# A transformer layer on one core: the first head group's transfers on three engines, and small reorderings of TensorE's, ScalarE's and VectorE's work

## The diff under test

It does five things. The first head group's 24 transfers, 12 each on SP and ScalarE before, are issued by SP (10), ScalarE (8) and GpSimd (6, on a semaphore of their own). In the first 24 steps TensorE turns probabilities before it weighs. The second transpose N goes ahead of the last of a step's three pieces. One tanh and swish of the gate (chunk 4) goes to the beginning of its step. In the second stage the third product lags three tiles behind instead of two with four buffers instead of three, the results' work moves by one tile, and the last tiles of the last two products are done in two halves of 256 tokens, with two third products between the halves of the very last.

```diff
@@ -50,6 +50,7 @@
 EARLY = (("P", 0), ("N", 0))
+MIDDLE = ("N",)
 LAG_NORM, LAG_TURN, LAG_WEIGH = 2, 3, 4
@@ -59,7 +60,8 @@
 GLU_UNITS = 16
-SILU_STEP = {0: (0, 1), 1: (2, 3), 3: (4, 5), 4: (6, 7)}
+SILU_STEP = {0: (0, 1), 1: (2, 3), 3: (5,), 4: (6, 7)}
+SILU_EARLY = {3: (4,)}
 GATE_EARLY = {1: (0,), 4: (4, 5), 5: (6,)}
@@ -90,13 +92,16 @@
 NOP = 3
-NH2 = 3
+NH2 = 4
+LAG_THIRD = 3
...
 W_AHEAD = 9
+
+HALVED = (TILES * PAIRS - QK - 1, TILES * PAIRS - 1)
 WO_STEP = 6
@@ -326,6 +331,7 @@
         ps_y = (banks[3:5], banks[5:7])
+        ps_half = (ps_tile[QK - 1], ps_y[0][0])
@@ -379,27 +385,27 @@
-            return 64 * (g // NQK + 1) + (20 * 16 if g % NQK == 0 else 0)
-
-        def first_group_high(eng, r):
-
-            for j in range(2):
+            return 64 * (g // NQK + 1) + (14 * 16 if g % NQK == 0 else 0)
+
+        def first_group_high(eng, r, js, landed):
+
+            for j in js:
                 at = HALF * (r + 2 * j)
...
                 q, k = qk_hi[at:at + HALF].bitcast(F32), qk_hi[64 + at:64 + at + HALF].bitcast(F32)
-                eng.dma_start(qk_s[0][lo:lo + 16, 0, j].bitcast(F32), q).then_inc(qk_in[0], 16)
-                eng.dma_start(qk_s[0][lo + 16:lo + 32, 0, j].bitcast(F32), q).then_inc(qk_in[0], 16)
-                eng.dma_start(qk_s[0][lo:lo + 16, 1, j].bitcast(F32), k).then_inc(qk_in[0], 16)
-                eng.dma_start(qk_s[0][lo + 32:lo + 48, 1, j].bitcast(F32), k).then_inc(qk_in[0], 16)
-
-        def first_group_low(eng, r):
-
-            for j in range(2):
+                eng.dma_start(qk_s[0][lo:lo + 16, 0, j].bitcast(F32), q).then_inc(landed, 16)
+                eng.dma_start(qk_s[0][lo + 16:lo + 32, 0, j].bitcast(F32), q).then_inc(landed, 16)
+                eng.dma_start(qk_s[0][lo:lo + 16, 1, j].bitcast(F32), k).then_inc(landed, 16)
+                eng.dma_start(qk_s[0][lo + 32:lo + 48, 1, j].bitcast(F32), k).then_inc(landed, 16)
+
+        def first_group_low(eng, r, js, landed):
+
+            for j in js:
                 at = HALF * (r + 2 * j)
                 lo = SLOT * r
-                eng.dma_start(qk_s[0][lo + 32:lo + 48, 0, j].bitcast(F32), qk_lo[at:at + HALF].bitcast(F32)).then_inc(qk_in[0], 16)
+                eng.dma_start(qk_s[0][lo + 32:lo + 48, 0, j].bitcast(F32), qk_lo[at:at + HALF].bitcast(F32)).then_inc(landed, 16)
                 eng.dma_start(qk_s[0][lo + 16:lo + 32, 1, j].bitcast(F32),
-                              qk_lo[64 + at:64 + at + HALF].bitcast(F32)).then_inc(qk_in[0], 16)
+                              qk_lo[64 + at:64 + at + HALF].bitcast(F32)).then_inc(landed, 16)
@@ -560,9 +566,9 @@
             sp.wait_ge(qk_high, 1)
-            first_group_high(sp, 0)
+            first_group_high(sp, 0, (0, 1), qk_in[0])
             sp.wait_ge(qk_low, 1)
-            first_group_low(sp, 0)
+            first_group_low(sp, 0, (0,), qk_in[0])
             sp.wait_ge(first_done, 6)
@@ -658,10 +664,10 @@
                     load_x1(2 * p)
-                if t == 26:
+                if t == 27:
                     results(2 * p)
                     load_x1(2 * p + 1)
-                if t == 6 and p > 0:
+                if t == 7 and p > 0:
                     results(2 * p - 1)
@@ -747,6 +753,8 @@
                     pe.wait_ge(qk_in[g % NQK], qk_count(g))
+                if T == 0:
+                    pe.wait_ge(first_in, 16 * 6)
                 k0 = max(i - 1, 0) * P
@@ -876,18 +884,26 @@
                     scores(T)
-                if LAG_WEIGH <= T < STEPS * NB + LAG_WEIGH:
+                b, f = divmod(T - FFN_AT, STEPS)
+                if LAG_WEIGH <= T < STEPS * NB + LAG_WEIGH and b >= 0:
                     weigh_behind(T - LAG_WEIGH)
...
                     prob_transpose(T - LAG_TURN)
+                if LAG_WEIGH <= T and b < 0:
+                    weigh_behind(T - LAG_WEIGH)
                 for use in misc_uses(T, True):
                     misc(*use)
-                b, f = divmod(T - FFN_AT, STEPS)
-                if 0 <= b < NB:
-                    for q in range(STEP_PIECES * f, STEP_PIECES * f + STEP_PIECES):
-                        piece(b, q)
-                for use in misc_uses(T, False):
-                    misc(*use)
+                late = misc_uses(T, False)
+                for i in range(STEP_PIECES):
+                    if i == STEP_PIECES - 1 and 0 <= b < NB:
+                        for use in late:
+                            if use[0] in MIDDLE:
+                                misc(*use)
+                    if 0 <= b < NB:
+                        piece(b, STEP_PIECES * f + i)
+                for use in late:
+                    if not (0 <= b < NB and use[0] in MIDDLE):
+                        misc(*use)
@@ -895,6 +911,8 @@
                 for t in range(NT):
+                    if U == ROWS * PAIRS - 1 and t == 2:
+                        pe.wait_ge(h2_split, U + 2)
                     if u % KH == 0 and t % 2 == 0:
@@ -924,6 +942,30 @@
                     pe.wait_ge(c_ready, 12 * p + QK * (o - 5) + m + 1)
+
+            def halved_tile(G):
+
+                p, t = divmod(G, TILES)
+                o = t // QK
+                w = wc_hi_lo[G % NW]
+                pe.wait_ge(wc_in[G % NW], 16 * (G // NW + 1))
+                tile_free(p, o, QK - 1)
+                if o == 5:
+                    pe.wait_ge(y_sum, 2 * (NB - 2) + 1)
+                for half in range(2):
+                    tok = HALVES[half]
+                    for kk in range(QK):
+                        at = slice(kk * P, (kk + 1) * P)
+                        for n, (wt, a) in enumerate(passes(w[:, 0, at], w[:, 1, at],
+                                                           op_hi[(PRODUCTS * p + o) % NOP][:, kk, tok],
+                                                           op_lo[(PRODUCTS * p + o) % NOP][:, kk, tok])):
+                            mm = pe.matmul(ps_half[half][:, tok], wt, a, start=(o == 5 and kk == 0 and n == 0),
+                                           stop=(kk == QK - 1 and n == 2), skip_group_check=True)
+                    if o == 6 and half == 0:
+                        mm.then_inc(h2_mm, 1)
+                        third(ROWS * PAIRS - 4)
+                        third(ROWS * PAIRS - 3)
+                mm.then_inc(h2_mm, 1)
@@ -951,13 +993,16 @@
             for G in range(TILES * PAIRS):
-                tile(G)
+                if G in HALVED:
+                    halved_tile(G)
+                else:
+                    tile(G)
                 if G == 2:
                     pe.wait_ge(w3_split, 1)
-                if G - 2 in units:
-                    third(units[G - 2])
-            for G in range(TILES * PAIRS - 2, TILES * PAIRS):
-                third(units[G])
+                if G - LAG_THIRD in units and G < TILES * PAIRS - 1:
+                    third(units[G - LAG_THIRD])
+            third(ROWS * PAIRS - 2)
+            third(ROWS * PAIRS - 1)
@@ -1102,6 +1147,16 @@
                 m = u if u < KH else (QK + u - KH if u < KH + QK else u - KH - QK)
+                if U == ROWS * PAIRS - 1:
+                    for half in range(2):
+                        tok = HALVES[half]
+                        act.wait_ge(c_ready, 12 * PAIRS + half)
+                        act.activation(h2_s[U % NH2][:, tok], h2_s[U % NH2][:, tok], ACT.Gelu,
+                                       scale=sh2_s[:, m:m + 1]).then_inc(h2_ready, 1)
+                        act.wait_ge(h2_ready, U + 1 + half)
+                        act.wait_ge(w3_done, U - NH2 + 1)
+                        act.activation(h2_hi[U % NH2][:, tok], h2_s[U % NH2][:, tok], ACT.Copy).then_inc(h2_hi_ready, 1)
+                    return
                 act.wait_ge(c_ready, 12 * p + u - QK + 1)
@@ -1115,9 +1170,10 @@
             act.wait_ge(qk_high, 1)
-            first_group_high(act, 1)
+            first_group_high(act, 1, (0,), qk_in[0])
             act.wait_ge(qk_low, 1)
-            first_group_low(act, 1)
+            first_group_low(act, 0, (1,), qk_in[0])
+            first_group_low(act, 1, (0,), qk_in[0])
             qk_top(0, 1)
@@ -1130,6 +1186,9 @@
                     bx_top(a, 1)
+                if b is not None:
+                    for m in SILU_EARLY.get(f, ()):
+                        gate_tanh(b, m)
                 if T < STEPS * NB and T % NT:
@@ -1378,6 +1437,9 @@
                     bx_low(a, 1)
+                if b is not None:
+                    for m in SILU_EARLY.get(f, ()):
+                        swish(b, m)
                 if T < STEPS * NB:
@@ -1437,6 +1499,24 @@
                 dve.wait_ge(h2_mm, G + 1)
+                if G in HALVED:
+                    U = ROWS * p + t - 12
+                    dve.wait_ge(u3_ready, QK * p + m + 1)
+                    dve.wait_ge(h2_split, U - NH2 + 1)
+                    for half in range(2):
+                        tok = HALVES[half]
+                        if half == 1 and o == 6:
```

(53 more changed lines are left out.)

## The computation

```python
def attn(x, Wqkv, Wout):            # x: 8 x 512 x 256, 16 heads of 16
    q, k, v = split_heads(x @ Wqkv)
    q, k = rope(q), rope(k)
    s = q @ k.T / 4                  # a token sees itself and the 127 before it
    w = softmax(where(allowed, s, -inf))
    return merge_heads(w @ v) @ Wout

def ffn(x):                          # 256 -> 1024 -> 1024 -> 1024 -> 256
    h = silu(x @ w1.T * s1) * (x @ w2.T * s2)
    h = gelu(h @ h1.T * sh1)
    h = gelu(h @ h2.T * sh2)
    return h @ w3.T * s3

x = layernorm(x + attn(x))
x = layernorm(x + ffn(x))
```

## The kernel as it stood

| | |
|---|---|
| time before, median of 3 runs | 1330.14 us (1329.58 to 1330.65) |
| profiled execution, its own time | 1330.4 us |
| its span | 1328.5 us |
| TensorE busy | 1254.5 us (94%) |
| VectorE busy | 805.8 us (61%) |
| ScalarE busy | 647.4 us (49%) |
| GpSimd (POOL) busy | 535.9 us (40%) |
| mean granted TensorE clock | 0.971 |

### Its profile

How to read it: one execution, slowest core, us unless ns; L and a number is a source line. 1 busy time by engine, 2 the same in 40 slices (tenths; PEclk the granted TensorE clock), 3 DMA queues, 4 the chain that set the end, 5 groups by cost and what they waited for, 6 DMA issues and landing times.

```text
span 1328.5 us, 21477 instructions
## 1 busy us (share of the span) xinstructions
PE 1254.5 (94%) x7116; PEld 988.9 (74%) x7116; DVE 805.8 (61%) x1495; ACT 647.4 (49%) x1855; POOL 535.9 (40%) x549
## 2 busy tenths in 40 slices
PE   5678989999999999999999999999999999999997
PEld 3446667777777777777777777788888888788886
DVE  4777745764764765675675672318767557557554
ACT  3664654644554554454464452247484274364332
POOL 2553664543452352353254471229644114104201
PEclk7768999999999999999999999999999999999999
DMA  5873599587579579578569977788795574574531
GB/s 140 253 207 80 180 283 317 175 253 251 190 215 297 171 201 314 175 202 298 189 193 303 326 248 246 278 302 306 267 388 177 192 265 162 184 276 159 160 109 48
DMA packets 111133, 298.31 MB, mean 225 GB/s; under 512 B 13552, under 2 KB 22384, under 8 KB 110896
## 3 DMA queue, kind: packets, MB, share of 16 engines
q1 hardware_dynamic: 110736, 296.55, 68.6%
q10 hardware_dynamic: 288, 0.39, 0.2%
HBM read 206.72 MB, written 81.00 MB: 217 GB/s over the span
## 4 chain that ended last, share of the span: by engine, by line
PE 76%; DVE 7%; issue 5%; POOL 4%; ACT 3%; DMA 3%; SPq 2%; DVEq 0%; ACTq 0%; POOLq 0%
PE bank L846 36%; PE bank L945 17%; PE bank L903 5%; PE bank L770 4%; PE bank L783 4%; PE bank L756 3%; PE bank L681 3%; PE bank L701 2%; DVE op_lo L1315 1%; PE bank L690 1%; POOL r L1576 1%; DMA ring_raw<-in_wffn 1%; DVE h_lo L1457 1%; ACT prob L995 1%; POOL r L1581 1%
## 5 line engine op out<-in xcount | busy, mean ns | idle before, releaser
L945 PE MATMUL bank<-op_hi,wc 128*128 128x512 f32 x896 | 286.8, 390 | 0.0
L1546 POOL TENSOR_TENSOR prob<-prob,inv 128x512 f32<-128x512 f32 x128 | 133.1, 1041 | 205.2 <-DVE inv L1243 205.2
L846 PE MATMUL bank<-h_hi,ring_hi 128*128 128x512 f32 x512 | 206.5, 403 | 5.2 <-POOL ring_lo L1519 4.7
L846 PE MATMUL bank<-h_hi,ring_lo 128*128 128x512 f32 x512 | 200.8, 392 | 0.0
L846 PE MATMUL bank<-h_lo,ring_hi 128*128 128x512 f32 x512 | 199.9, 390 | 0.0
L995 ACT ACTIVATE prob<-merged_s,low 128x128 f32<-128x128 f32 x512 | 198.3, 397 | 0.6 <-PE bank L770 0.5
L945 PEld LDWEIGHTS bank<-op_hi,wc 128*128 128x128 f32 x896 | 168.5, 188 | 33.9
L985 ACT ACTIVATE merged_s<-bank 128x256 f32<-128x256 f32 x192 | 63.1, 381 | 267.0 <-PE bank L756 266.7
L945 PE MATMUL bank<-op_lo,wc 128*128 128x512 f32 x448 | 175.0, 391 | 0.0
L1315 DVE TENSOR_TENSOR op_lo<-r,op_hi 128x512 fp32r<-128x512 f32 x112 | 97.0, 870 | 61.2 <-ACT op_hi L1074 60.9
L1219 DVE COPY_PREDICATED merged_s<-take_s,bank 128x256 f32<-128x256 uint8 x192 | 74.0, 439 | 95.8 <-ACT merged_s L985 94.6
(11 more groups left out here) (127 smaller groups left out, 2562.2 us busy)
## 6 DMA issues: line engine op xcount, KB each, us to landing
ring_hi<-w_hi_d SPq DMA_DIRECT2D x84, 512.0 KB, 5.4
ring_lo<-w_lo_d SPq DMA_DIRECT2D x84, 512.0 KB, 6.5
wc<-wc_d SPq DMA_DIRECT2D x84, 512.0 KB, 3.6
qk_s<-qk_d SPq DMA_DIRECT2D x124, 192.0 KB, 5.1
h_d<-h_s SPq DMA_DIRECT2D x64, 256.0 KB, 5.2
r<-h_d SPq DMA_DIRECT2D x64, 256.0 KB, 5.9
qk_d<-qk_hi SPq DMA_DIRECT2D x28, 512.0 KB, 6.6
wc_d<-wc SPq DMA_DIRECT2D x28, 512.0 KB, 6.1
```

The source lines that it names most:

```text
L846: mm = pe.matmul(acc[:, :], w, a, start=(first and n == 0), stop=(last and n == 2))
L945: mm = pe.matmul(ps_tile[m][:, :], wt, a, start=(o in OPENS and kk == 0 and n == 0), stop=(kk == QK - 1 and n == 2), skip_group_check=True)
L1546: pool.tensor_tensor(p[:], p[:], inv[T % 2][:].unsqueeze(2).broadcast_to([P, GH, P]), ALU.mult).then_inc(prob_ready, 1)
```

## Timing with the edit

New time over old: 0.9835, so faster.

The kernel takes 1308.42 us (1306.23 to 1310.69) against 1330.39 us before on the same chip: a ratio of 0.9835, with a 95% interval of 0.9817 to 0.9854, which is 22 us less. The profiled execution after took 1310.69 us with a span of 1308.9 us, against 1328.5 us; its mean granted TensorE clock is 0.972, against 0.971.

The account below looks back on a forecast made before the run. TensorE, busy 94% of the span, was taken to bound nearly the whole kernel, so only its holes could be won: 5 + 5 + 2 + 7 + 1.5 = 20.5 us, less 2.5 us given back, gives 1312 us, range 1305 to 1322.

Parts of the forecast that it names:

- The second product's lag: Last product, second stage: a lag of three tiles with four buffers wins about 7 of 7.8 us waiting for h2_lo.
- the forecast that these win little: Halved last tiles of the last products: they keep the work of the tail and win little.
- Early tanh and swish: Gating at the GLU: an early tanh and swish wins about 5 us of 7.8 us of waits for swish.
- The strongest way to the other side: Early tanh and swish delay scores' copy and merge 0.6 us in eight blocks, POOL issues late: 1335 us; slower given 0.02.
- Second turn: Second turn moved ahead of a block's last piece: wins 2 of the 3.8 us of waiting at bx_lo.
- The turning ahead of the weighing: First 24 steps: VectorE starts its next masks some 1.08 us sooner; half of 10.7 us of mask waits counted, 5 us.
- the first head group's transfers: Kernel start: with ten transfers on SP instead of twelve, at about 0.7 us each, about 1.5 us go.
- The give-back: Across the kernel: 2.5 us of the summed gains lost where a released step meets its next wait.

## Review

### Why the prediction came true, and where its terms did not

The main cause of the 22 us is that TensorE no longer waits in two places of the pipeline of steps and in one of the second stage: by the profiles the pipeline became 10.2 us shorter (785.2 to 775.0 us) and the second stage 9.4 us (407.5 to 398.1 us), while the start and the tail kept their length. Put alone on the kernel before, the second stage's part (the lag of three tiles with four buffers, the halved tiles and the moved results) won 10.8 us (interval 8 to 13), the early tanh and swish 6.1 us (4 to 8), and the second turn ahead of the last piece 4.7 us (2 to 7). The two parts at the start together won 1.5 us (0 to 3). The four add up to 23 us.

- **The second product's lag, forecast at 7 us of 7.8 us of waiting for h2_lo: right in kind, too small.** All seven waits for the split h2 went. In the profiles a wait costs more than its row: a 512-column matmul's row lasts 0.39 us, but the next matmul of a stream starts 0.23 us after it, so by that count a broken stream loses 0.16 us beside the gap that the profile shows. 7.8 + 7 x 0.16 is 8.9 us, an estimate, against 9.4 us measured in the stage. The tail behind the last product keeps its 9.9 us, and the seven waits all lay ahead of the halved tiles, so the forecast that these win little held. The Trainium skill, "TensorE: Matmul & The Clock Gate", section "Step-by-step: what each phase is for", says that back to back the drain of one matmul overlaps the fill of the next, and that one standing alone pays for it; the trace is in line with it, with 0.39 us against 0.23 us, though the end of a matmul's row is modelled by the profile.
- **Early tanh and swish, forecast at 5 us of 7.8 us: too small.** The waits for swish went whole, and in the run with this part alone the pipeline became 8.4 us shorter. The strongest way to the other side, that VectorE's and ScalarE's earlier work would hold up the scores, did not show: no wait for merged scores appeared in the pipeline.
- **Second turn, forecast at 2 us of 3.8 us of waiting for bx_lo: too small.** Alone it shortened the pipeline by 5.5 us.
- **The turning ahead of the weighing (5 us) and the first head group's transfers (1.5 us): the step of the prediction that failed.** The forecast took half of the 10.7 us of waits for masks as won, and took a lead at the first scores as a lead at the end. The first scores did start 1.87 us sooner, but the first feed-forward piece came at 125.90 us against 125.95 us, and with the two parts alone the kernel took 1329.2 us, 1.5 us less than before and at most 3.1 us, which excludes the 6.5 us. In the profile of the whole change two places absorbed the lead. ScalarE waits for the first feed-forward weights ahead of its copies of scores, and they were ready 1.0 us sooner, not 1.9 us (45.07 to 44.05 us). Then POOL's splits of those weights stand ahead of its probabilities, so waits for POOL took the place of waits for VectorE's masks (waits for prob 2.1 to 8.4 us). With the two parts alone, TensorE still had 1.6 us of lead at the second block's scores and lost it in a longer wait for that block's q and k (3.3 to 5.4 us), which landed no sooner. That the early splits of the weights hold the start was shown by moving them to later steps: 4.0 us less on the kernel before. That they alone hid the two parts was refuted: with later splits the first feed-forward piece came another 0.9 us sooner with the change, and between profiles of the same code it differed by 1.5 us. Which of VectorE, POOL and the q, k path through HBM takes the rest there stays open, and the two parts were not run apart.
- **The give-back, forecast at 2.5 us where a released step meets its next wait: not settled.** The early tanh and swish alone shorten the pipeline by 8.4 us and the second turn alone by 5.5 us, but both together by 10.2 us, 3.7 us less than their sum. With both in, TensorE waits 3.3 us for reloaded weights, against 0.7 and 1.0 us with one part each and 0.5 us before, which would be about 2 us of it. But these waits are not a fixed price of the two parts: they were 2.0 us in a run with neither (the parts at the start alone) and 1.4 us with the whole change and later splits, where the pipeline took 772.0 us, 13.2 us less than before. Between profiles whose pipeline is the same code it differed by up to 2.7 us.

So the forecast of 1312 us came out 3.6 us above the measured 1308.4 us. By the parts run alone, three terms were too small by 7.6 us together (3.8, 1.1 and 2.7 us), in part, by the estimate above, because the restart of a stream was left out, and the two at the start were too large by 5 us. The parts alone add up to 23 us and together won 22 us, so the give-back was about 1 us by the times, a difference well inside their intervals. That the total came so near was in part luck: terms 7.6 us too small and terms 5 us too large offset each other.

### What to carry to other kernels

A lead won at the start of a pipeline can be lost at the next thing that several engines meet at: here 1.87 us at the first scores were gone at the first feed-forward piece, behind a load of weights, the splits of these weights, and a block's q and k that did not come sooner. Look for that meeting point before counting the lead. A wait of an engine that is otherwise full can be worth more than its row: the three stretches here became shorter by 0.6 to 1.7 us more than their rows of waits, which fits a loss of 0.16 us at each break, though one profile's scatter is of the same size. And before a missing microsecond is put down to a wait that has come up, look at that wait in the other runs: the one for reloaded weights ranged from 0.5 to 3.3 us, and reached 2.0 us with nothing of the pipeline changed.

### What the runs showed of the hardware that was not expected

GpSimd issued its six transfers faster than SP and ScalarE theirs: behind the first of each engine, its issues took 0.58 to 0.61 us and started about 0.55 us apart, against 0.68 to 0.74 us and 0.7 us apart (timeline of the kernel after):

```profile
18.02 0.58 POOL L398 DMA_DIRECT2D qk_s<-qk_hi  x1
18.09 0.68 SPq L398 DMA_DIRECT2D qk_s<-qk_hi  x1
...
18.46 0.68 ACTq L398 DMA_DIRECT2D qk_s<-qk_hi  x1
```

GpSimd's landed 2.5 to 2.6 us after issue (medians). The Trainium skill, "DMA: Bandwidth & Descriptors", section "Issuing engines are not separate DMA queues", says that transfers of all three engines run on the same 16 DMA engines and that spreading the issues saves only the time of the sequencers. The trace agrees on the saving: the first scores started 2.9 us after the last issue of all before (ScalarE's, at 24.86 us) and 2.6 us after it with three engines (SP's, at 23.23 us), so most of the 1.87 us is the 1.6 us by which that last issue came sooner.
